# One step of the shared expert's second half, not three, ahead of the sorted tiles

## The edit

The constant EARLY goes from 3 to 1: only step 6 stands ahead of the sorted tiles, and steps 7 and 8 run behind them, `up` and `down`. VectorE's loop ahead of the tiles ends with step 6 too, so the low part of the weights of expert 7, which stood in step 7, now follows that of expert 6 inside step 6. ScalarE's split already fell within step 6.

```diff
-EARLY = 3
+EARLY = 1
...
             for H in range(1, SFT + EARLY):
                 gate(H)
-                if H < E1:
-                    expert_lo(H)
+                expert_lo(H)
+                if H == SFT:
+                    expert_lo(H + 1)
                 hidden_lo(H)
```

## What the kernel has to compute

```python
xf = x.reshape(-1, c)                                   # 1024 x 256
router = xf @ gate_w.T                                  # 8 experts
probs = softmax(router)
top_p, top_i = jax.lax.top_k(probs, 2)
...
h = silu(einsum('nc,efc->enf', xf, expert_fc1)) * einsum('nc,efc->enf', xf, expert_fc2)   # f = 176
out_e = einsum('enf,ecf->enc', h, expert_proj)
y = einsum('ne,enc->nc', combine, out_e)
shared = silu(xf @ shared_fc1.T) * (xf @ shared_fc2.T) @ shared_proj.T                    # f = 704
y = y + sigmoid(xf @ shared_gate_w.T) * shared
```

## Where the time went without the edit

| | |
|---|---|
| median of 3 runs | 953.68 us (952.8 to 954.12) |
| the profiled execution: its own time | 952.96 us |
| its span in the profile | 951.2 us |
| PE (TensorE) busy | 692.8 us, 73% |
| DVE (VectorE) busy | 634.4 us, 67% |
| ACT (ScalarE) busy | 424.0 us, 45% |
| POOL (GpSimd) busy | 439.0 us, 46% |
| mean granted TensorE clock | 0.901 of full speed |

### Profiler output for the unedited kernel

One profiled execution on the slowest core, in us unless ns is written; L12 is line 12 of the kernel. 1 busy time (PEld: TensorE's weight loads), 2 busy tenths in 40 slices (PEclk: granted clock), 3 DMA queues, 4 the chain that ended last, 5 costly groups with the idle time before them and its releaser, 6 DMA issues. The chain is left out here.

```text
span 951.2 us, 14045 instructions
## 1 busy us (share of the span) xinstructions
PE 692.8 (73%) x3542; PEld 548.9 (58%) x3542; DVE 634.4 (67%) x1417; ACT 424.0 (45%) x1170; POOL 439.0 (46%) x451
## 2 busy tenths in 40 slices
PE   1137939999300369889889888988988884758994
PEld 1124427778200257767777766767776663647993
DVE  5978312333367268888988888888888876645645
ACT  1012522222300356656666666676666552524421
POOL 1301743443477466655655655665565302640015
PEclk9966969999755679999999999999999997888997
DMA  8274236898263400000000000000000003441323
GB/s 351 112 250 151 100 112 194 270 286 249 96 197 116 160 22 24 24 23 22 19 3 22 22 22 22 22 0 22 22 22 12 1 1 121 141 155 39 117 91 121
DMA packets 65882, 89.35 MB, mean 94 GB/s; under 512 B 6432, under 2 KB 58288, under 8 KB 64560
## 3 DMA queue, kind: packets, MB, share of 16 engines
q1 hardware_dynamic: 57984, 72.72, 23.4%
q0 software_dynamic: 4608, 12.59, 4.1%
q10 hardware_dynamic: 3248, 3.54, 1.1%
HBM read 50.29 MB, written 34.34 MB: 89 GB/s over the span
## 5 line engine op out<-in xcount | busy, mean ns | idle before, releaser
L921 PE MATMUL prob_bank<-ident,prob 128*128 128x128 f32 x512 | 82.3, 284 | 47.4 <-DVE prob L1124 47.4
L921 PEld LDWEIGHTS prob_bank<-ident,prob 128*128 128x128 f32 x512 | 58.4, 142 | 84.0 <-DVE prob L1124 76.7
L1024 ACT ACTIVATE prob<-score_bank,neg_max 128x512 f32<-128x512 f32 x128 | 88.3, 690 | 24.4 <-DVE neg_max L1115 24.3
L1115 DVE TENSOR_REDUCE neg_max<-score_bank 128x1 f32<-128x512 f32 x128 | 87.2, 682 | 12.3 <-PE score_bank L912 12.2
L1124 DVE TENSOR_SCALAR prob<-prob,inv_total 128x512 f32<-128x512 f32 x128 | 90.4, 706 | 4.5
L1196 POOL TENSOR_TENSOR rope_c<-raw_q,cos_q 128x512 f32<-128x512 f32 x32 | 40.7, 1273 | 87.2 <-ACT raw_q L993 85.9
L627 PE MATMUL eup<-exT,w 128*128 128x256 f32 x256 | 62.3, 387 | 0.8 <-ACT exT L654 0.6
L352 POOL DMA_INDIRECT xbuf<-b_h,b_send x32 | 33.1, 1033 | 61.7 <-DVE b_send L490 52.2
L941 PE MATMUL out_bank<-wo,oT 128*128 (+1 forms) x256 | 60.7, 380 | 0.7 <-ACT oT L1036 0.7
L678 DVE TENSOR_TENSOR ehid<-eup,egate 128x256 f32<-128x256 f32 x32 | 13.6, 425 | 70.9 <-ACT egate L657 70.9
L1200 POOL TENSOR_TENSOR roped<-rope_c,rope_s 128x512 f32<-128x512 f32 (+1 forms) x48 | 57.2, 1192 | 3.8
(11 more groups left out here) (419 smaller groups left out, 2141.0 us busy)
## 6 DMA issues: line engine op xcount, KB each, us to landing
xbuf<-zeros SPq DMA_DIRECT2D x8, 1024.0 KB, 16.6
w<-in_w SPq DMA_DIRECT2D x32, 256.0 KB, 3.3
ex<-xbuf SPq DMA_DIRECT2D x32, 256.0 KB, 3.7
ybuf<-ey SPq DMA_DIRECT2D x32, 256.0 KB, 3.0
r_raw<-in_expert_w SPq DMA_DIRECT2D x8, 608.0 KB, 3.9
w<-in_w SPq DMA_DIRECT2D x32, 128.0 KB, 4.0
kvbuf<-ctx_kv SPq DMA_DIRECT2D x8, 512.0 KB, 3.1
zs<-zT SPq DMA_DIRECT2D x16, 256.0 KB, 2.9
```

The costliest lines, as they stand in the source:

```text
L921: ins = pe.transpose(prob_bank[t % 2][:, c * P:(c + 1) * P], prob[t % 4][:, c * P:(c + 1) * P], k.ident[:, :])
L1024: act.activation(prob[t % 4][:, :], score_bank[t % 2][:, :], ACT.Exp, bias=neg_max[:, t % 4:t % 4 + 1], accum_out=total[:, t % 4:t % 4 + 1 ...
L1115: dve.tensor_reduce(neg_max[:, t % 4:t % 4 + 1], score_bank[t % 2][:, :], AX, ALU.max, negate=True).then_inc(m.bias_ready, 1)
```

## Timing with the edit

Change in run time: +0.34%.

The changed kernel takes 957.69 us (median of 20 runs, 953.24 to 960.38), the kernel before 953.64 us (20 runs, 951.68 to 959.04). The ratio is 1.0034 with a 95% interval of 1.0020 to 1.0048: 3.2 us slower, 1.9 to 4.6. The profiled execution took 958.94 us with a span of 957.2 us, 6.0 us more than before.

A forecast was written before the change was run, and what follows sets the result against it. The prediction took the last stage's path to run through TensorE before and behind the tiles. -3.4 and +5.5 us gave +2.1 us, plus 0.2 us for the clock: 956.0 us, 8 times in 10 between 954.9 and 957.5.

The forecast's parts named there:

- The front, -3.4 us: Before the sorted tiles: the tiles begin about 3.4 us earlier, at about 863.8, though 5.45 us of TensorE work goes.
- The tail, +5.5 us: Behind the tiles: the two up-steps come back in full, 2 x 2.76 = 5.52 us; the chain at the end stays.
- The clock at the start of the tiles, +0.2 us: First tiles: TensorE's longer idle can hold its clock low over more of them, adding an estimated 0.2 us.
- The other side, the additions waiting for gathered rows: Final additions: if they waited on the gather, it would hide later up-steps, about 950.3 us; faster by over 0.2%: 0.04.

## Afterwards

### Why the prediction was right, and where its sum was off

**Direction: right.** It forecast 956.0 us, 2.3 us above before, and gave a slowdown over 0.2% the best chance. The measured ratio is 1.0034 (1.0020 to 1.0048), or 3.2 us; 953.68 x 1.0034 is 956.9 us. The median of the 20 runs, 957.69 us, lies 0.2 us above the top of the forecast range of 954.9 to 957.5. Two further comparisons of the same kernels gave 0.5 and 2.3 us. That the first one lay clear of zero was partly luck: in the second the interval includes no change.

**Main cause.** Two up-steps of TensorE were moved from in front of the sorted tiles to behind them, and only part of the time came back in front. Behind the tiles the stretch from the first down-step to the first addition grew from 20.85 to 26.61 us, since two up-steps at 2.76 us stand there in full. In front, the stretch from step 6 to the first tile fell only from 13.48 to 10.11 us: VectorE, which takes its list in order, now splits the weights of experts 6 and 7 (2 x 1.4 us) between two links of the chain that the first tile waits for. Before, those splits lay under steps 7 and 8. The two stretches grew from 34.33 to 36.72 us together, 36.90 and 36.69 in two repetitions. With the splits moved ahead of step 6, under TensorE's register loads, and everything else as in the changed kernel, they took 8.01 and 26.33 us (2.1 us off the front), 34.34 together: the loss of these stretches is gone. The same move in the kernel with three early steps left them at 34.26 us. Beside the 2.1 us of the splits, a lower clock costs 0.3 to 0.5 us in the last down-step and 0.25 us at the start of the tiles.

**The front, -3.4 us: right.** The first tile's earlier start was worked out as the end of the two splits plus the 1.16 us from the last low half of a hidden tile to the first tile's matmul. Three traces gave -3.37, -3.42 and -3.38 us. The step that carried it was to follow VectorE's program order and not to count the 5.45 us of removed matmuls as won.

**The tail, +5.5 us: right in kind, 0.2 to 0.5 us short.** The chain at the very end did not stay quite the same. The last down-step took 1.97, 2.23 and 1.97 us where it had taken 1.70. The windows of the changed kernel and of the kernel before (window, length, busy time by engine, granted clock, DMA share, GB/s) show the clock in front of it and in it:

```profile
940.70:943.40 2.70, 1.36 (x12) 1.15 (x10) 1.36 (x2) 1.20 (x2) 2.00 (x3) 1.00 0.32 97
943.40:945.40 2.00, 1.96 (x12) 1.67 (x12) 0.00 (x0) 0.00 (x0) 1.70 (x2) 0.82 0.38 107
```

```profile
935.00:937.70 2.70, 1.38 (x12) 1.17 (x10) 1.37 (x2) 1.22 (x2) 2.09 (x3) 1.00 0.32 97
937.70:939.50 1.80, 1.69 (x12) 1.48 (x12) 0.03 (x1) 0.00 (x0) 1.50 (x2) 1.00 0.38 100
```

While TensorE waits for the last hidden tile, it is half idle in both kernels. In the changed one the granted clock then falls to 1.2 GHz for part of the last down-step (0.82 of full speed on average, 0.70 in a repetition); in the kernel before it stayed at 2.4 GHz. With the splits moved ahead the last down-step took 1.71 us at the full clock and the tail 26.33 us, 5.48 more than before, so the two up-steps are the 5.5 us and the clock is the rest. Why it falls in one order of work and not in the others is not shown: in this kernel too TensorE was busy 1.38 of the 2.70 us in front of the last down-step. The Trainium skill, "TensorE: Matmul & The Clock Gate", section "What's actually happening", states that the gate has only these two levels, half and full rate. By that rule 0.82 and 0.70 are means of a stretch that has both, and the last down-step is between its full-rate 1.70 us and twice that, as measured.

**The clock at the start of the tiles, +0.2 us: right in size.** The low clock was there before too. In the first 5 us of the tiles the granted clock is 0.66 in the kernel before and 0.60 in the changed one:

```profile
867.24:872.24 5.00, 5.00 (x23) 4.81 (x24) 1.63 (x5) 1.67 (x5) 0.00 (x0) 0.66 0.13 42
```

```profile
868.95:873.95 5.00, 5.00 (x22) 4.85 (x23) 1.56 (x5) 1.51 (x6) 0.00 (x0) 0.60 0.08 26
```

At 5 us, the difference of 0.06 is worth 0.3 us of full-rate work by estimate. From the first tile's first matmul to the first down-matmuls of a tile it took 5.62 and 5.61 us in two traces of the kernel before and 5.86, 5.85 and 5.87 us in three of the changed one, 0.25 us more. The tiles as a whole hide this: 51.6, 51.9 and 51.6 us against 53.1 and 52.0 us before, where late tile rows scatter by more than the term. That the size fits is partly luck, as the estimate came from the three up-steps ahead of the tiles (10.28 us where 8.3 would be the full rate) and not from these matmuls, and the term does not follow the idle time: with the splits moved ahead TensorE idled less in front of the tiles, and the same stretch took 6.82 us.

**The other side, the additions waiting for gathered rows: did not happen.** The gather, issued in 16 parts by GpSimd, ended its last issue at 945.69 in the changed kernel's trace, and the additions began at 947.18. In the kernel before the last issue ended at 944.03 and the additions, begun at 941.23, ran at one token block per 0.92 us, each part in turn on VectorE, with no wait for a transfer in the chain. Had they been held by the gather, an earlier gather would have shortened the tail; instead it grew by the up-steps.

**What stays open.** The two stretches give +2.4 to +2.6 us, with the start of the tiles +2.6 to +2.8, and the three comparisons 3.2, 0.5 and 2.3 us. The intervals of the first and the third (1.9 to 4.6 and 1.0 to 3.6 us) hold these sums; that of the second ends at 2.0 us. From step 6 to the first addition, late rows included, the changed kernel took 88.3 to 88.8 us and the kernel before 87.5 and 86.3 us, 0.9 to 2.6 us less; whether its late rows are chance alone, two traces cannot say. The scatter between executions is the size of the effect; where the difference between the sessions lies was not settled.

### What to carry to other kernels

The two up-steps moved here from one place on the path to another could at best come out even; what decided was what filled the vacated time. Before moving a step away, list what the other engines did under it in program order: here 2 x 1.4 us of weight splits on VectorE lost their cover and kept 2.1 of the 5.5 us that were removed. Where one engine is stalled anyway, such as under 7.7 us of TensorE's register loads, is the place for that preparation: the two stretches won back their whole loss there, though a longer stretch at the low clock in the tiles took 1.0 us of it. And an effect of 0.3% with executions 9 us apart is read from marks inside the stage, not from two spans.

### What the runs showed of the hardware that was not expected

- The granted clock at the start of the tiles repeats for each order of work and depends on it. Over the first 5 us it was 0.66 in both traces of the kernel before and in the one with three early steps and the splits moved ahead of step 6, 0.60 in all three of the changed kernel, and 0.50 with two early steps and with one early step and the splits moved ahead. In that last kernel TensorE idled less in front of the tiles than in the changed one, and still the clock stayed at 1.2 GHz longer; its tiles took 52.58 us against 51.6 to 51.9.

```profile
865.98:870.98 5.00, 5.00 (x19) 4.81 (x20) 1.26 (x4) 1.24 (x4) 0.00 (x0) 0.50 0.12 41
```

- The stage's start scattered by up to 5.1 us between executions with the same instructions ahead of it (791.21 to 796.28 in eight traces), while the two stretches of one kernel agreed within 0.3 us.
